# Attention buffers laid out by sample, an explicit order of steps and weight splits, all low halves on VectorE, masked keys on ScalarE

**Trace summary.** One profiled execution on the slowest core, in us unless ns is written; L12 is line 12 of the kernel. 1 busy time (PEld: TensorE's weight loads), 2 busy tenths in 40 slices (PEclk: granted clock), 3 DMA queues, 4 the chain that ended last, 5 costly groups with the idle time before them and its releaser, 6 DMA issues. The chain is left out here.

```text
span 396.1 us, 7650 instructions; the slowest of 8 cores (393.0 to 396.1 us)
## 1 busy us (share of the span) xinstructions
PE 247.6 (63%) x3052; PEld 184.9 (47%) x3052; DVE 225.7 (57%) x498; ACT 147.3 (37%) x276; POOL 165.9 (42%) x183
## 2 busy tenths in 40 slices
PE   0225987599877585868498416921208998786770
PEld 0112445246656463646155304521207887676760
DVE  2476547545716625575409656378575957785630
ACT  1016340345444014121525404643415675553540
POOL 6610404180833200511405073265542557777633
PEclk9999995599989868555558855675557999998995
DMA  8968200023232000130202131322541332333321
GB/s 189 221 136 198 78 3 16 7 61 81 60 86 62 2 2 2 41 102 1 80 2 60 40 102 40 99 76 65 149 124 41 50 53 43 48 48 46 48 24 20
DMA packets 21603, 25.79 MB, mean 65 GB/s; under 512 B 4268, under 2 KB 16816, under 8 KB 21568
## 3 DMA queue, kind: packets, MB, share of 16 engines
q1 hardware_dynamic: 18112, 21.18, 20.3%
q0 software_dynamic: 3456, 4.13, 7.3%
HBM read 22.37 MB, written 2.93 MB: 64 GB/s over the span
## 5 line engine op out<-in xcount | busy, mean ns | idle before, releaser
L551 POOL TENSOR_TENSOR wexps<-stage,wexps 128x576 f16<-128x576 f32 (+2 forms) x32 | 47.1, 1491 | 24.0 <-ACT wexps L1243 23.9
L876 PE MATMUL banks<-ident,z 108*128 108x108 f16 x108 | 10.7, 273 | 52.5 <-DVE z L1418 52.5
L851 POOL DMA_INDIRECT out_dram<-yg,row_out x18 | 31.6, 1756 | 25.8 <-DMA out_dram<-yg,row_out 16.3
L842 POOL DMA_INDIRECT xg<-z_rows,row_in x18 | 29.6, 1646 | 16.5 <-DVE row_in L1654 7.2
L876 PEld LDWEIGHTS banks<-ident,z 108*128 108x128 f16 x108 | 8.5, 131 | 55.2 <-DVE z L1418 46.3
L788 POOL TENSOR_SCALAR rstd<-mv 108x3 f32<-108x3 f32 x8 | 2.1, 264 | 75.8 <-DVE mv L1391 75.7
L1710 DVE TENSOR_TENSOR he<-he,he 128x384 f16<-128x384 f32 x36 | 19.8, 558 | 20.8 <-ACT he L1348 19.5
L1243 ACT ACTIVATE wexps<-stage 128x768 f16<-128x768 f32 (+1 forms) x32 | 23.3, 757 | 6.4 <-DMA stage<-in_L_ffn_W_dram 4.7
L1295 ACT ACTIVATE prob<-banks 108x1800 f32<-108x1800 f32 x6 | 10.0, 1671 | 30.3 <-PE banks L999 30.3
L1248 ACT ACTIVATE xT<-banks 128x972 f16<-128x972 f16 x10 | 9.8, 982 | 30.1 <-PE banks L876 30.0
L1347 ACT ACTIVATE he<-banks 128x384 f32<-128x384 f32 x36 | 17.7, 491 | 7.1 <-PE banks L1183 6.3
(11 more groups left out here) (244 smaller groups left out, 681.9 us busy)
## 6 DMA issues: line engine op xcount, KB each, us to landing
stage<-in_L_ffn_W_dram SPq DMA_DIRECT2D x16, 288.0 KB, 3.1
stage<-in_L_ffn_W_dram SPq DMA_DIRECT2D x8, 384.0 KB, 3.4
stage<-in_L_ffn_W_dram SPq DMA_DIRECT2D x16, 192.0 KB, 3.9
xin_first<-in_x_dram SPq DMA_DIRECT2D x6, 392.0 KB, 6.5
xin_last<-in_x_dram SPq DMA_DIRECT2D x6, 392.0 KB, 7.9
z_rows<-z SPq DMA_DIRECT2D x2, 324.0 KB
stage<-in_L_attn_mlp_w_dram SPq DMA_DIRECT2D x2, 288.0 KB, 3.2
out_dram<-hx SPq DMA_DIRECT2D x2, 243.0 KB
```

Of the source, the lines that this page charges most:

```text
L551: engine.tensor_tensor(dst[1], stage[slot_of[k]][r, 0:n], dst[0][r], ALU.subtract).then_inc(done, 1)
L842: pool.indirect_dma_start(out=xg[i % NXG][:, :], out_offset=None, in_=z_rows, in_offset=rows_of(row_in, i))\
L851: pool.indirect_dma_start(out=out, out_offset=rows_of(row_out, i), in_=yg[i % NYG][:, :], in_offset=None, compute_op=ALU.add).then_inc(add ...
L876: ins = nc.tensor.transpose(o[:, part * L + t * P:part * L + (t + 1) * P], s.x16[:, t, part * DA:(part + 1) * DA], ident16[0:P, 0:P])
```

**Timings so far.**

- time, median of 3 runs: 398.53 us (397.91 to 399.61)
- time of the profiled execution: 397.89 us
- its span, slowest core (all cores): 396.1 us (393.0 to 396.1)
- TensorE busy: 247.6 us, 63%
- VectorE busy: 225.7 us, 57%, 498 instructions
- ScalarE busy: 147.3 us, 37%, 276 instructions
- GpSimd busy: 165.9 us, 42%, 183 instructions
- GpSimd, low halves of the experts (line 551): 47.1 us, 32 instructions, mean 1491 ns
- VectorE, layer norm scale (line 1397, `xn<-hx`): 9.3 us, 6 instructions, mean 1606 ns
- VectorE, layer norm affine (line 1408): 12.8 us, 18 instructions, mean 761 ns
- ScalarE, copy of 128x972 float16 (line 1248): 9.8 us, 10 instructions, mean 982 ns
- GpSimd, masked keys (line 795): 7.6 us, 4 instructions, mean 1912 ns

**Reference program.**

```python
def _L0_attn_ref(x, ...):                       # x is (L, D) = (324, 192), 12 heads of 16, HID 768
    xn = _ln(x, ln1_g, ln1_b)
    q, k, v = heads(xn @ attn_qkv_w + attn_qkv_b)
    scores = jnp.where((j > i) | (j <= i - 64), -10000.0, q @ k.T / 4)
    ao = softmax(scores) @ v @ attn_proj_w + attn_proj_b
    q2, k2, v2 = split(xn @ ssm_qkv_w + ssm_qkv_b)
    q2, k2 = elu(q2) + 1.0001, elu(k2) + 1.0001
    so = causal_linear_attention(q2, k2, v2) @ ssm_out_w + ssm_out_b
    x2 = x + (ao + _ln(so, ssm_ln_g, ssm_ln_b)) @ out_w + out_b
    return x2 + gelu(_ln(x2, lnm_g, lnm_b) @ mlp_w1 + mlp_b1) @ mlp_w2 + mlp_b2

def _L0_ffn_ref(x, Wg, bg, W1, b1, W2, b2):     # 8 experts, TOP_K = 2
    scores, idx = jax.lax.top_k(xt @ Wg + bg, TOP_K)
    h = gelu(einsum('td,edh->eth', xt, W1) + b1)
    y = einsum('eth,ehd->etd', h, W2) + b2
    return einsum('te,etd->td', comb(scores, idx), y)

h = concatenate([patch_tokens(x), txt], axis=1)
h = h + _L0_attn_ref(_layernorm(h), ...)
h = h + _L0_ffn_ref(_layernorm(h), ...)
```

**Modification.** Four things change. The attention and the linear attention buffers lie by sample, so that pieces of experts 1 to 3 wait for sample 0 alone, and those of experts 4 and 5 for sample 1 (`FREED`). The order of the two samples' steps is a written list (`TURNS`; it ends with 11 steps of sample 1), and so is the step behind which each engine makes each piece (`CUTS`, here cut): the last pieces come on ScalarE behind step 7 of sample 1's MLP, on VectorE behind its step "z". All 56 low halves are made on VectorE. The keys masked by head (`k_other`, `sk_other`) are made by ScalarE instead of GpSimd, and the rows of biases are split one stage later.

```diff
 
-        attention = Region(experts.start + EB, 20864)
-        linear_attention = Region(attention.start + attention.size, (NE - 1) * EB - attention.size)
+        attention = [Region(experts.start + at, EB) for at in (EB, 2 * EB + 27168)]
+        linear_attention = [Region(experts.start + at, 27168) for at in (2 * EB, 2 * EB + 27168 + 10432)]
         pixels = region(13024)
...
+                r = attention[n].take
                 self.q, self.k, self.k_other = (r(f"{m}{n}", [128, 2, 2, L], fp16) for m in ("q", "k", "k_other"))
                 self.va_rows = r(f"va{n}", [P, T, VW])
                 self.va = heads(self.va_rows)
 
-                r = linear_attention.take
-                self.before_keys = linear_attention.at
+                r = linear_attention[n].take
...
-        LENGTHS = dict(reduce=2.6, patches=1.2, tokens=5.5, norm0=1.5, norm1=2.5, norm1b=3.0, x_T=2.0, qk=4.0, values=4.0,
-                       scores=6.2, probs=6.2, ssm=4.0, ao_split=1.5, ao_T=1.5, so_T=3.0, so_out=3.0, norm2=1.2, proj=3.5,
-                       sum_T=1.5, out=3.5, norm3=1.0, norm3b=1.5, x2_T=1.5, mlp=2.2, norm4=2.0, z=2.5, z_T=1.5, gate=3.0)
-        BEHIND = {("reduce", 0): 22.1}
+
+        TURNS = ((0, 10), (1, 1), (0, 1), (1, 1), (0, 2), (1, 4), (0, 1), (1, 1), (0, 1), (1, 1), (0, 1), (1, 1), (0, 1), (1, 2),
+                 (0, 1), (1, 4), (0, 1), (1, 2), (0, 1), (1, 1), (0, 1), (1, 1), (0, 2), (1, 1), (0, 3), (1, 1), (0, 1), (1, 1),
+                 (0, 3), (1, 1), (0, 1), (1, 1), (0, 1), (1, 1), (0, 1), (1, 1), (0, 2), (1, 1), (0, 2), (1, 2), (0, 1), (1, 1),
+                 (0, 2), (1, 1), (0, 3), (1, 2), (0, 1), (1, 1), (0, 1), (1, 1), (0, 1), (1, 1), (0, 1), (1, 2), (0, 1), (1, 1),
+                 (0, 2), (1, 11))
+
+
+        CUTS = dict(act={(0, "reduce", 3): 1, (0, "reduce", 4): 1, (1, "reduce", 1): 1, (0, "x_T", None): 1, (1, "reduce", 2): 1,
...
+                        (1, "out", None): 1, (0, "mlp", 7): 2, (1, "x2_T", None): 1, (0, "z_T", None): 1, (1, "mlp", 5): 1,
+                        (1, "mlp", 7): 1},
+                    dve={(0, "tokens", None): 1, (0, "norm1", None): 1, (0, "norm1b", None): 1, (0, "x_T", None): 1,
+                        (1, "reduce", 4): 1, (0, "values", None): 3, (1, "tokens", None): 1, (0, "scores", 0): 1, (1, "x_T", None): 2,
...
+                        (1, "so_T", None): 6, (0, "mlp", 0): 4, (0, "mlp", 1): 1, (1, "so_out", None): 1, (1, "norm2", None): 1,
+                        (1, "sum_T", None): 1, (0, "mlp", 6): 2, (0, "z", None): 2, (1, "mlp", 0): 1, (1, "mlp", 1): 1,
+                        (1, "mlp", 6): 1, (1, "z", None): 1},
+                    pool={})
 
         def order_of(engine):
 
-            turns = []
-            for n in range(S):
-                at = now = behind = 0.0
-                for i, (name, k) in enumerate(STEPS):
-                    behind = BEHIND.get((name, k), behind)
-                    at = max(at, now + n * behind)
-                    now += LENGTHS[name]
-                    turns.append((at, n, i, (n, name, k)))
-            return [step for _, _, _, step in sorted(turns, key=lambda turn: turn[:3])]
+            made, order = [0] * S, []
+            for n, count in TURNS:
+                order += [(n, name, k) for name, k in STEPS[made[n]:made[n] + count]]
+                made[n] += count
+            assert made == [len(STEPS)] * S, made
+            return order
 
         read_before = {}
 
...
 
-        AT_ATTENTION_END = NPB + PER_EXPERT
...
-        def cuts(order):
-
-            early = dict(norm0=2, norm1=2, qk=2, scores=2, probs=2)
-            late = dict(ssm=2, so_T=1, norm2=1, proj=2, out=2, norm3=1, norm3b=1, x2_T=1, mlp=1, norm4=2, z=2,
-                        gate=len(all_pieces))
-            after, k, open_to = {}, 0, AT_ATTENTION_END
-            for step in order:
-                n, name, m = step
-                if n == S - 1 and (name, m) == ("scores", NR):
-                    open_to = AT_LINEAR_END
-                if n == S - 1 and (name, m) == ("ssm", NR + 1):
-                    open_to = len(all_pieces)
-                count = early.get(name, 0) if n == 0 else late.get(name, 0) if open_to > AT_ATTENTION_END else 0
-                after[step] = range(k, min(k + count, open_to))
-                k = max(k, after[step].stop)
-            assert k == len(all_pieces)
-            return after
-
-        cut_after = cuts(order_of("act"))
-
-        LOW_BEHIND = {"dve": 2, "pool": 2}
-
-        def lows(engine):
-            order = order_of(engine)
-            pieces_after, after = cuts(order), {step: [] for step in order}
-            for i, step in enumerate(order):
-                after[order[min(i + LOW_BEHIND[engine], len(order) - 1)]] += pieces_after[step]
-            return after
+
+        FREED = {NPB + PER_EXPERT: (0, ("o", NR - 1)), NPB + 2 * PER_EXPERT: (0, ("so_T", NR - 1)),
+                 NPB + 4 * PER_EXPERT: (1, ("o", NR - 1)), NPB + 5 * PER_EXPERT: (1, ("so_T", NR - 1))}
 
         setup = sem("setup")
         columns_loaded, rows_loaded = sem("columns_loaded"), sem("rows_loaded")
@@ -527,8 +517,19 @@
         split_hi = sem("split_hi")
 
         split_lo, split_lo_pool = sem("split_lo"), sem("split_lo_pool")
-        POOL_KINDS = ("wide", "rest", "rows")
+        POOL_KINDS = ()
         on_pool = [k >= NPQ and kind in POOL_KINDS for k, (kind, *_) in enumerate(all_pieces)]
+
+        def cuts(engine):
+
+            mine = [k for k in range(len(all_pieces)) if engine == "act" or on_pool[k] == (engine == "pool")]
+            after, made = {}, 0
+            for step in order_of(engine):
+                count = CUTS[engine].get(step, 0)
+                after[step] = mine[made:made + count]
+                made += count
+            assert made == len(mine), (engine, made, len(mine))
+            return after
 
         def wait_cut(eng, count):
 
@@ -789,40 +790,25 @@
                 pool.wait_ge(s.eps_added, k + 1)
                 pool.tensor_tensor(s.rstd[:, 0:m, :], s.rstd[:, 0:m, :], mhalf[:, 0:m, :], ALU.pow).then_inc(s.rstd_ready, 1)
 
-            def other_keys(s, c):
-
-                wait_read(pool, s, ("qk", 2 * c + 1))
-                pool.tensor_scalar(s.k_other[:, c, :, :], s.k[:, c, :, :], other_rows[:, c:c + 1], None, ALU.mult).then_inc(s.k_other_ready, 1)
-
             def elu_rest(s, m):
 
                 pool.wait_ge(s.elu_hi, m + 1)
                 dst, src = ((s.sq, s.sqT), (s.sk, s.skT))[m % 2]
                 pool.tensor_tensor(dst[:, m // 2, 1, :], src[:, m // 2, :], dst[:, m // 2, 0, :], ALU.subtract).then_inc(s.elu_lo, 1)
-                if m % 2:
-                    pool.wait_ge(s.elu_lo, m + 1)
-                    pool.tensor_scalar(s.sk_other[:, m // 2, :, :], s.sk[:, m // 2, :, :], other_rows[:, m // 2:m // 2 + 1], None, ALU.mult)\
-                        .then_inc(s.sk_other_ready, 1)
 
             def add_h0(s):
                 pool.wait_ge(s.x16_ready, 5)
                 pool.tensor_tensor(s.hx[:, :, :], s.hx[:, :, :], s.h0[:, :, :], ALU.add).then_inc(s.h0_done, 1)
 
-            def qk(s, half):
-                if half == 0:
-                    for c in range(2):
-                        other_keys(s, c)
-
             def scores(s, r):
                 for m in (2 * r - 2, 2 * r - 1) if r in (1, 2) else ():
                     elu_rest(s, m)
 
-            low_after = lows("pool")
+            low_after = cuts("pool")
 
             def after(n, name, k):
                 for m in low_after[n, name, k]:
-                    if on_pool[m]:
-                        cut_low(nc.gpsimd, pool, m)
+                    cut_low(nc.gpsimd, pool, m)
 
             run_steps("pool", dict(
                 ssm=nothing, reduce=nothing, so_T=nothing,
@@ -975,7 +961,7 @@
                         for m in range(2):
                             wait_read(pe, s, ("qk", m))
                     else:
-                        pe.wait_ge(s.k_other_ready, r)
+                        pe.wait_ge(s.k_other_ready, chunk_of(r) + 1)
                     if r == 2:
                         wait_read(pe, s, ("qk", 2))
                     open_all(s, ("score", r))
@@ -1226,15 +1212,14 @@
         def _(act):
             A = nc.scalar.activation
 
+            cut_after = cuts("act")
+
             def split_piece(k):
 
                 kind, n, dst, _ = all_pieces[k]
-                if k == AT_ATTENTION_END:
-                    for s in samples:
-                        wait_full(act, s, ("o", NR - 1))
-                if k == AT_LINEAR_END:
-                    for s in samples:
-                        wait_full(act, s, ("so_T", NR - 1))
+                if k in FREED:
+                    n_of, name = FREED[k]
+                    wait_full(act, samples[n_of], name)
                 act.wait_ge(piece[slot_of[k]], landed_at[k])
                 if kind == "biases":
```

(70 more changed lines are left out.)

**After the run.** New time over old: 0.9427, so faster.

The changed kernel takes 376.32 us (median of 4 runs, 374.13 to 381.07), the kernel before 398.22 us beside it (396.79 to 399.61). The ratio is 0.9427, with a 95% interval of 0.9377 to 0.9477. The highest run, 381.07 us, had one die at a lower clock throughout and is left out of the ratio. The prediction was 381.5 us, 373 to 390.

What follows compares the result with a forecast made beforehand. The prediction took the hand-over to the routed experts, from the first gather on, as the bound, left unchanged; ahead of it 14 us and in the middle 3 us would go: 398.5 - 14 - 3 = 381.5 us, range 373 to 390.

Steps and rivals of the forecast that it cites:

- GpSimd's low halves hold VectorE up: At the last norm's scalings, VectorE and GpSimd hold each other up; with no low half on GpSimd 6.2 us go.
- the predicted 6.2: Last norm's three scalings on VectorE: 7.28 us beside GpSimd's low halves, 1.12 us away from them, so 6.2 us go.
- the late pieces held up the places: Behind sample 1's gate, last weight pieces delay places and store; cut behind step "z", places follow 7.9 us earlier.
- the 14 forecast: Ahead of the first gather: faster last-norm scalings and no late pieces behind the gate, together about 14 us gained.
- this term came free: Last cut moved from behind sample 1's gate to behind step "z": places 7.9 us earlier, store's wait gone, no cost listed.
- The middle: Between the kernel's ends, a near balance: 6 us of added low halves on the path against 9 us back.
- A net 3 us: Gain forecast for the middle, taken off 398.5 us beside the 14 us.
- a fifth of 33 us: 44 low halves added on VectorE, about 33 us; perhaps a fifth, 6 us, on the path, as VectorE is 57% busy.
- 9 us back: In the middle: norms not waiting behind GpSimd, other norm instructions no longer slowed, weights perhaps earlier for sample 0: 9 us.
- the masked keys are a side matter: Eight masked copies on ScalarE, some 5 us, should stay off the path.
- some 5: Time of the eight masked copies on ScalarE, by line 1248 (982 ns for 972 columns).
- The way to the slow side: Pieces ahead of their loads stall VectorE and ScalarE, most of 33 us on the path: about 402 us; slower, chance 0.07.

**Why the prediction was right, and what it got wrong.**

**Main cause.** The kernel went from 398.2 to 376.3 us because work ahead of the routed experts ended 22.2 us earlier (first gather at 271.35 instead of 293.54 us); the routed stage itself kept its length (102.6 and 103.8 us). Two causes carry it. First, the 44 low halves of the weights (the part of a float32 weight that its float16 copy leaves over) left GpSimd for VectorE: done alone on the kernel before it gave 390.5 us (0.9749 of that kernel's time on the same chip), and taken back alone from the changed kernel it gave back 3.9 points (0.9818 for 0.9427). Second, the written order of steps together with the written places of the weight pieces. With the low halves on VectorE in all four, and "old places" for the rule of before with its counts raised so that no piece is left behind the gate: old order and old places gave 0.9801, the new order with old places 0.9818, the old order with the new sequence of places 0.9876, and both new 0.9427. Either alone brought nothing that stands clear of the intervals, the pair 3.7 points. (The old pair also had the joint layout of buffers, and its masked keys on GpSimd; those put back alone in the changed kernel gave 0.9505, with an interval that overlaps that of 0.9427.) The traces of the slowest cores show why it takes both. From sample 1's third norm through its MLP to its last norm, the new places cut the time in either order, from 42.2 to 28.2 us in the old and from 46.9 to 31.5 in the new. In the old order they brought that third norm 18.8 us later (248.53 for 229.75 us), in the new order not (226.02 for 228.51).

**That GpSimd's low halves hold VectorE up** was the right reading. In the kernel before the last norm's three scalings took 7.28 us beside five low halves on GpSimd, in the changed kernel 0.96 us; the saving of 6.3 us is the predicted 6.2. With only the low halves moved, the affine of the norms fell from 761 to 411 ns, and with only the low halves moved back it rose to 502 and the scalings from 553 to 993 ns. The page "SBUF — State Buffer" of the Trainium skill, section "SBUF: two separate sides", says that VectorE and GpSimd share a pair of ports as an exclusive lock held for a whole instruction, when VectorE's instruction runs in a two-port mode or has two SBUF inputs while GpSimd's reads SBUF. The trace agrees as far as it goes: the affine and the MLP's low halves, with two inputs in SBUF, were lengthened, and the reduction whose only input is PSUM took 1574 ns in both kernels, also beside low halves. One wait was longer than a single instruction of GpSimd: a scaling took 4155 ns in the kernel before, beside a run of low halves of which none in that kernel took over 2016 ns. A second effect goes the same way: on GpSimd the norms' roots stood behind low halves, and VectorE's waits for them ahead of the affine fell from 6.8 to 3.2 us with only the low halves moved. How the gain divides between the two was not separated.

**That the late pieces held up the places (the slots of the tokens, which the first gather needs) and the store** was right as a term of the sum: 7.9 us were predicted to go between the gate's last VectorE instruction and the places, and 7.6 went (from start to start 8.1 us became 0.5); from the root of the last norm (the reciprocal root that GpSimd computes) to the first gather 28.5 us became 13.8, 14.7 us against the 14 forecast.

**The step that failed** is that this term came free. The prediction let the late pieces vanish from behind the gate and put no price on the places that they go to. With that rule's counts raised in the kernel before and nothing else changed, which brings the late pieces ahead of sample 1's last norm, it took 403.9 us (1.012): the wait behind the gate went, but the root of the last norm came at 281.48 instead of 265.04 us, 7.8 us of that before sample 1's third norm and 8.6 between it and the last, where ScalarE stood before loads (4.46 us for one). Even with the low halves on VectorE the move brought nothing (391.9 us against 390.5). It pays only with the written order and the written places, which bring pieces forward, out of that MLP: 31.5 us from sample 1's third norm to its last, where the rule with raised counts, on the written order, gave 46.9.

**The middle was sized too small.** A net 3 us was forecast ahead of the last norm, 7.5 us were measured (257.53 for 265.04). The cost was put at a fifth of 33 us on the path, and 9 us back, neither of them read from a row. VectorE's busy time rose by only 4.6 us for some 32 us of new work (26.4 us for the experts' 32 low halves): what it did before had been lengthened by nearly as much, 16.3 us in three groups alone (the norms' affine 12.8 to 6.4 us, the scalings 9.3 to 3.0, the MLP's low halves 9.4 to 5.8). With only the low halves moved, the last root already came 5.1 us earlier (259.92 for 265.04), more than the 3 us forecast for all of the middle. The middle is thus 4.5 us of the 5.2 by which the forecast of 381.5 us stands above the measured time. That it came so near is in part luck, since the term that was taken as free pays only with an order and places that the sum did not weigh. That the masked keys are a side matter is not contradicted (0.9505 with them back on GpSimd, for 0.9427); on ScalarE the eight lasted 0.82 to 0.84 us each, 6.6 in all, where some 5 were forecast.

**The way to the slow side** that was named, engines standing in their lists before loads (about 402 us), did not come about but is real: with the order of steps and the masked keys put back as before, and each piece behind the step that the change names for it, the kernel took 402.5 us (1.0062), and ScalarE's copies of the experts' weights waited 23.8 us for loads, where the changed kernel's wait 13.7. VectorE was busy for no longer in it (230.8 us for 230.3), so its idle share, by which the prediction weighed the risk, does not tell. A loop through the stage buffers has a part in it (low half, free buffer, load, copy on ScalarE, next low half): with the old order and the new sequence of places (0.9876) a passage of 11.7 us on the path was spent in it. That it makes the whole loss is not shown.

**What stays open.** The layout by sample was not tried by itself: it is what lets pieces of experts 1 to 3 be made before sample 1 has left its attention buffers, and the run with the old places on the written order kept it, unused. Nor was it tried whether places fitted to the old order would reach the changed kernel's time.

**What to carry to other kernels.**

When elementwise work stands on a GpSimd that is otherwise idle, look at VectorE's durations for one operation and shape: where the mean is well above the minimum (761 against 403 ns here), the busy engine may be paying for the idle one. Here the same low halves also took 850 ns each on VectorE and 1491 on GpSimd. Where engines walk fixed lists and loads reuse a few buffers, work that is taken away from one place needs another, and its wait can go with it: price the place that it goes to, and take the order of steps and the places of loads as one thing, since here either changed alone brought nothing and both together 3.7 points.

**What the runs showed of the hardware.**

Beside GpSimd's low halves some of VectorE's instructions were lengthened and others not. A scaling of 108x192 float32 in SBUF took 368 ns at the least and 4155 beside low halves, and a cast of 108x12 out of SBUF 1606 ns at the most, where the changed kernel's takes 173; the reductions out of PSUM kept 1574 and 608 ns. Whether the place of the input decides it or the operation, these rows don't separate. What GpSimd's masked keys (1.91 us each) do to such instructions isn't shown either: with them alone on GpSimd the affine stayed at 411 ns, but none of it ran beside them. In the kernel before, a reduction out of PSUM and the cast behind it, both beside low halves:

```profile
103.57 2.51 POOL L551 TENSOR_TENSOR wm<-stage,wm 128x576 f16<-128x576 f32 x2
...
104.49 1.57 DVE L1487 TENSOR_REDUCE nmax<-banks 108x8 f32<-108x1368 f32 x1
...
106.03 3.23 POOL L551 TENSOR_TENSOR wexps<-stage,wexps 128x768 f16<-128x768 f32 x2
106.09 1.61 DVE L1491 CAST nmax<-nmax 108x12 bf16<-108x12 f32 x1
```

Line 1397 in the kernel before (duration min/median/max in ns):

```profile
L1397 DVE TENSOR_SCALAR xn<-hx,mv,rstd x6: 368/914/4155, 236.1 to 272.9; 108x192 f32<-108x192 f32 x6
```

The copy with a scale on ScalarE took less than half the time of GpSimd's product for the same 128x648 float16, 1.56 us for two against 1.91 for one:

```profile
49.45 1.56 ACT L1262 ACTIVATE k_other<-k,other_rows 128x648 f16<-128x648 f16 x2
```
